# A graph-attention and attention block on Trainium2: W_out in three fp32r passes, attention probabilities normalised on DVE

## The diff under test

W_out and the activated features (h) are each split into an fp32r hi part (ScalarE) and a lo part (VectorE), and the product takes three fp32r matmuls per 128 features. The probabilities of the second attention are multiplied by the reciprocal sums on VectorE before they are transposed, in two halves; the spread, the two transposes per graph and their read-out are gone, and the read-out of the product moves to ScalarE. The value bias is no longer added to v: one small product bv times Wo is added to the output bias once. W_heads is loaded and split in three column chunks in place of four heads, the first lo part on VectorE. W_out lands in the buffer of x, which is loaded after it is split. Rings XT, WH, EM, V, Y3 and FIN lose one buffer each. The two order tables and the bank table are all new; FILL has 8 + 2 + 1 dummy products at the start, and 3 late ones, for 9 + 4 + 2 + 2.

```diff
 FILL = {
-    ("spread_a", 0): 9,
-    ("features0", 0): 4,
-    ("features0", 1): 2,
-    ("features2", 0): 2,
+    ("spread_a", 0): 8,
+    ("features0", 0): 2,
+    ("features2", 0): 1,
+    ("out_projection", 4): 3,
 }
...
-        R_XT, R_WH, R_E1, R_P1T, R_EM, R_E2, R_P2T, R_GAT = 5, 5, 3, 2, 3, 3, 2, 4
-        R_GT, R_HID, R_Y1, R_X1T, R_QK, R_V, R_E3, R_P3T, R_AT, R_Y3, R_FIN = 2, 2, 4, 2, 2, 3, 3, 2, 2, 3, 3
+        R_HT = 2
+        R_XT, R_WH, R_E1, R_P1T, R_EM, R_E2, R_P2T, R_GAT = 4, 4, 3, 2, 2, 3, 2, 4
+        R_GT, R_HID, R_Y1, R_X1T, R_QK, R_V, R_E3, R_P3T, R_AT, R_Y3, R_FIN = 2, 2, 4, 2, 2, 2, 3, 2, 2, 2, 2
...
             def features_out(g, half):
...
                 for t in range(half * HALF, half * HALF + HALF):
-                    last = mm(dst, em[g % R_EM][:, t, :], wout[:, t, :], start=(t == 0), stop=(t == HT - 1))
+                    mm(dst, hi[:, t, :], wout_lo[:, t, :], start=(t == 0), stop=False)
+                    mm(dst, hi[:, t, :], wout_hi[:, t, :], start=False, stop=False)
+                    last = mm(dst, lo[:, t, :], wout_hi[:, t, :], start=False, stop=(t == HT - 1))
...
+            def value_bias(_):
...
+                for k in range(KT):
+                    last = mm(dst, bvc[:, k:k + 1].to_broadcast([128, 128]), ffn_w[:, 2, k, :], start=(k == 0),
+                              stop=(k == KT - 1))
...
             def transpose_p3(g, half):
-                pe.wait_ge(s_nb3, 2 * g + half + 1)
-                for r in (2 * half, 2 * half + 1):
-                    pe.wait_ge(*read_out(f"sc{r}", g))
+                pe.wait_ge(s_p3, 2 * g + half + 1)
...
-            def broadcast_r3(g):
-                pe.wait_ge(s_r3wide, g + 1)
-                dst = take("rb", g)
-                for t in range(KT):
-                    last = transpose(dst[:, t * N:(t + 1) * N],
-                                     r3_wide[g % R_AT][:, 4 * t:4 * t + 4, :].rearrange("p h d -> p (h d)"), ident)
-                last.then_inc(s_rbmm, 1)
...
+            def w_out_hi(q):
+                act.wait_ge(s_wout, 16)
+                part = slice(q * HT // 4, (q + 1) * HT // 4)
+                activation(wout_hi[:, part, 0:F], wout_in[:, part, :], ACT.Copy).then_inc(s_wouthi, 1)
+
+            def h_hi(g, b):
+                act.wait_ge(*read_out(f"h{b}", g))
+                wait(act, s_womm, g - R_HT + 1)
+                part = slice(HALF * b, HALF * (b + 1))
+                activation(ht_hi[g % R_HT][:, part, :], em[g % R_EM][:, part, :], ACT.Copy).then_inc(s_hhi, 1)
...
-            def spread_r3(g):
...
-            def rb_out(g):
...
+            def at_out(g):
+                act.wait_ge(s_atmm, g + 1)
+                wait(act, s_y3mm, g - R_AT + 1)
+                activation(at[g % R_AT][:, :, :], split_tile("at", g, KT), ACT.Copy).then_inc(bank_of("at", g), 1)
...
+            def w_out_lo(q):
+                part = slice(q * HT // 4, (q + 1) * HT // 4)
+                dve.wait_ge(s_wouthi, q + 1)
+                V.tensor_tensor(wout_lo[:, part, 0:F], wout_in[:, part, :], wout_hi[:, part, 0:F].bitcast(fp32),
+                                ALU.subtract).then_inc(s_woutlo, 1)
+
+            def h_lo(g, b):
+                part = slice(HALF * b, HALF * (b + 1))
+                dve.wait_ge(s_hhi, 2 * g + b + 1)
+                V.tensor_tensor(ht_lo[g % R_HT][:, part, :], em[g % R_EM][:, part, :],
+                                ht_hi[g % R_HT][:, part, :].bitcast(fp32), ALU.subtract).then_inc(s_hlo, 1)
...
-            def recip3(g):
-
-                for r in range(4):
+            def norm3(g, half):
+
+                part = slice(4 * half, 4 * half + 4)
+                for r in (2 * half, 2 * half + 1):
                     dve.wait_ge(*read_out(f"sc{r}", g))
-                V.reciprocal(r3[g][:, :], sum3[g][:, :]).then_inc(s_r3, 1)
+                V.reciprocal(r3[g][:, part], sum3[g][:, part]).then_inc(s_r3, 1)
+                dve.wait_ge(s_r3, 2 * g + half + 1)
+                V.tensor_tensor(e3[g % R_E3][:, part, :], e3[g % R_E3][:, part, :], per_head(r3[g][:, part]),
+                                ALU.mult).then_inc(s_p3, 1)
...
-            def at_norm(g):
...
```

More of the change, by code:

```diff
@@ L37 @@
-        ("out_projection", (153, 154, 157, 171, 174, 183, 190, 191)),
+        ("spread_a", (0, 1, 2, 5)),
[7 rows of a table added]
+        ("features_out_a", (33, 39, 48, 54, 69, 71, 91, 92)),
+        ("features_out_b", (35, 43, 50, 65, 70, 75, 97, 102)),
[3 rows of a table added]
+        ("transpose_gat", (67, 76, 86, 100, 107, 108, 117, 120)),
+        ("ffn_up", (85, 103, 110, 122)),
+        ("value_bias", (89,)),
+        ("ffn_down", (90, 94, 109, 114, 116, 118, 126, 127)),
+        ("transpose_x1", (104, 112, 123, 125, 133, 134, 147, 149)),
@@ L38 @@
+        ("keys", (119, 128, 140, 153)),
+        ("queries", (121, 131, 145, 158)),
[5 rows of a table added]
+        ("out_projection", (144, 151, 156, 166, 171, 181, 183, 184)),
     ],
     "scalar": [
-        ("x_hi", (0, 3, 9, 10, 13, 14, 16, 30)),
-        ("w_heads_hi", (1, 2, 5, 6)),
[10 rows of a table removed]
-        ("wo_out", (61, 62, 73, 100, 113, 120, 124, 138)),
[3 rows of a table removed]
[L56 to L59, removed]
@@ L60 @@
-        ("x1t_hi_out", (135, 136, 143, 146, 164, 166, 171, 175)),
-        ("k_out", (140, 151, 169, 183)),
-        ("q_out", (148, 154, 172, 184)),
[4 rows of a table removed]
-        ("rb_out", (163, 165, 173, 185, 186, 192, 201, 202)),
+        ("x_hi", (0, 2, 6, 7, 20, 22, 27, 31)),
+        ("w_heads_hi", (1, 3, 4)),
+        ("wh_out0", (5, 9, 13, 15, 48, 53, 82, 83)),
+        ("wh_out1", (8, 10, 11, 12, 77, 78, 100, 102)),
+        ("w_out_hi", (14, 16, 17, 18)),
[10 rows of a table added]
+        ("wo_out", (52, 79, 80, 101, 108, 118, 146, 152)),
[3 rows of a table added]
@@ new lines @@
+        ("exp_gat", (94, 110, 123, 142, 147, 148, 161, 164)),
+        ("attn_hi", (111, 114, 115)),
+        ("gt_out", (124, 125, 133, 149, 155, 156, 165, 167)),
+        ("hidden_out", (132, 153, 160, 169)),
+        ("x1t_hi_out", (158, 163, 170, 171, 178, 179, 191, 193)),
+        ("k_out", (166, 173, 185, 196)),
+        ("q_out", (168, 177, 194, 202)),
+        ("exp3a", (172, 181, 187, 195, 199, 205, 211, 213)),
+        ("v_out", (174, 176, 183, 189, 206, 208, 215, 217)),
+        ("exp3b", (175, 182, 188, 198, 201, 207, 212, 214)),
@@ L99 @@
-        ("at_norm", (160, 167, 189, 208, 209, 227, 238, 240)),
[4 rows of a table removed]
-        ("final_norm", (196, 197, 202, 224, 229, 239, 249, 250)),
+        ("w_low0", (2,)),
+        ("fold_heads", (4, 5, 9, 10)),
+        ("masks", (7,)),
+        ("w_out_lo", (11, 12, 13, 14)),
+        ("max1", (17, 19, 24, 29, 32, 42, 48, 51)),
+        ("fold_out", (18, 21, 23, 25)),
+        ("normalise1", (20, 22, 37, 40, 43, 54, 68, 69)),
+        ("elu1a", (26, 35, 44, 49, 58, 61, 76, 78)),
+        ("fold_out_split", (27,)),
[3 rows of a table added]
@@ L105 @@
+        ("late_masks", (41,)),
[8 rows of a table added]
+        ("bias_sum", (92,)),
[15 rows of a table added]
+        ("final_norm", (213, 214, 232, 236, 250, 257, 264, 265)),
     ],
     "gpsimd": [
[L107 to L110, removed]
[4 rows of a table removed]
+        ("w_low1", (0,)),
+        ("w_low2", (1,)),
+        ("x_beta", (2, 6, 10, 14, 20, 23, 25, 28)),
+        ("gat_b2", (3, 5, 9, 12, 17, 19, 24, 29)),
+        ("attn_lo", (4, 7, 8)),
[4 rows of a table added]
@@ L118 @@
 BANKS = {
[11 rows of a table removed]
-    "gat": (7, 7, 0, 3, 7, 1, 3, 4),
[13 rows of a table removed]
-    "hid": (5, 4, 4, 6),
-    "k": (7, 6, 1, 2),
-    "q": (6, 4, 3, 5),
[11 rows of a table added]
+    "gat": (4, 3, 0, 0, 5, 3, 6, 1),
[13 rows of a table added]
+    "hid": (7, 6, 2, 4),
+    "k": (0, 3, 7, 6),
+    "q": (5, 1, 6, 0),
 }
@@ L165 @@
     "values3": ("v",),
+    "value_bias": ("bv",),
     "scores3": ("sc0", "sc1", "sc2", "sc3"),
@@ L214, in gat_then_attention_kernel @@
     KT = F // 128
-    GH = w_heads.shape[0]
+    GH = 4
     HF = GH * F
@@ L242, in sem @@
             return ctx.enter_context(nc.semaphore(name))
-        R_XT, R_WH, R_E1, R_P1T, R_EM, R_E2, R_P2T, R_GAT = 5, 5, 3, 2, 3, 3, 2, 4
-        R_GT, R_HID, R_Y1, R_X1T, R_QK, R_V, R_E3, R_P3T, R_AT, R_Y3, R_FIN = 2, 2, 4, 2, 2, 3, 3, 2, 2, 3, 3
-        const = sb("const", [128, 128 + 3 * KT])
+        R_HT = 2
+        R_XT, R_WH, R_E1, R_P1T, R_EM, R_E2, R_P2T, R_GAT = 4, 4, 3, 2, 2, 3, 2, 4
+        R_GT, R_HID, R_Y1, R_X1T, R_QK, R_V, R_E3, R_P3T, R_AT, R_Y3, R_FIN = 2, 2, 4, 2, 2, 2, 3, 2, 2, 2, 2
+        const = sb("const", [128, 128 + 4 * KT])
         ident = const[:, 0:128]
         cols = const[:, 128:].rearrange("p (b t) -> p b t", t=KT)
-        b1c, bqc, bkc = (cols[:, i, :] for i in range(3))
+        b1c, bqc, bkc, bvc = (cols[:, i, :] for i in range(4))
         bqs = sb("bqs", [128, KT])
@@ L258, in gat_then_attention_kernel @@
```

(136 more changed lines are left out.)

58 lines of the change are left out of this document (15 added, 43 removed), and 168 rows, old and new, of tables (BANKS, PROGRAM).

## What the kernel has to compute

```
h   = elu(gat_heads(x, adj, W_heads, a_heads))      # 4 heads of 256 -> 1024 features
out = gat_heads(h, adj, W_out, a_out)               # h @ W_out: 1024 -> 256
out = elu(out)
y   = relu(out @ w1 + b1) @ w2 + b2 + out
y   = layernorm(y) * gamma + beta
x   = layernorm(x + y)
q, k, v = x @ Wq.T + bq, x @ Wk.T + bk, x @ Wv.T + bv      # 8 heads of 32
attn = softmax(where(adj == 0, -inf, q @ k.T / sqrt(32)))
x   = layernorm(x + (attn @ v) @ Wo.T + bo)
# gat_heads: e = leaky_relu(f1[n] + f2[m]), masked softmax over m, times W h
```

## Baseline

| | before |
|---|---|
| median of 3 runs | 172.27 us (172.04 to 173.03) |
| the profiled execution, its own time | 171.6 us |
| its span, slowest core (all: 169.1 to 170.0) | 170.0 us |
| busy PE / PEld | 158.7 (93%) / 134.7 us (79%) |
| busy ACT / DVE / POOL | 119.3 (70%) / 109.4 (64%) / 40.3 us (24%) |
| granted TensorE clock of the cores | 0.992 to 1.000 |
| chain that ended last | PE 75%, DVE 9%, issue 8% |

### Profiler output for the unedited kernel

How to read it: one execution, slowest core, us unless ns; L and a number is a source line. 1 busy time by engine, 2 the same in 40 slices (tenths; PEclk the granted TensorE clock), 3 DMA queues, 4 the chain that set the end, 5 groups by cost and what they waited for, 6 DMA issues and landing times.

```text
span 170.0 us, 4554 instructions; the slowest of 8 cores (169.1 to 170.0 us)
## 1 busy us (share of the span) xinstructions
PE 158.7 (93%) x1177; PEld 134.7 (79%) x1177; DVE 109.4 (64%) x336; ACT 119.3 (70%) x417; POOL 40.3 (24%) x59
## 2 busy tenths in 40 slices
PE   5998999999999999999999899999899999998770
PEld 2577999999888889898888789798779778786640
DVE  1697249952576246339804973797998895779673
ACT  3344688999999999686525936577929959948700
POOL 0335000000000250622230774444422121011002
PEclk9999999999999999999999999999999999999997
DMA  3999997000000000000000000000000002000101
GB/s 110 245 308 251 301 190 224 0 4 0 2 0 4 2 0 6 0 0 0 4 0 0 4 0 6 0 0 0 6 0 6 0 2 96 0 6 31 37 31 62
DMA packets 4888, 8.22 MB, mean 48 GB/s; under 512 B 448, under 2 KB 3072, under 8 KB 4736
## 3 DMA queue, kind: packets, MB, share of 16 engines
q1 hardware_dynamic: 4496, 7.73, 16.0%
q10 hardware_dynamic: 368, 0.20, 0.7%
HBM read 6.89 MB, written 1.05 MB: 47 GB/s over the span
## 4 chain that ended last, share of the span: by engine, by line
PE 75%; DVE 9%; issue 8%; ACT 3%; POOL 2%; ACTq 1%; DVEq 1%; POOLq 0%
PE psum L506 17%; PE psum L494 8%; PE psum L449 4%; PE psum L442 4%; PE psum L445 4%; PE psum L643 3%; PE psum L615 3%; PE psum L543 3%; PE psum L552 2%; PE psum L635 2%; PE psum L474 2%; PE psum L482 2%; PE psum L571 2%; PE psum L527 2%; PE psum L573 2%
## 5 line engine op out<-in xcount | busy, mean ns | idle before, releaser
L506 PE MATMUL psum<-wout,em_all 128*128 128x258 f32 x128 | 30.0, 382 | 0.5 <-DVE em_all L941 0.5
L506 PEld LDWEIGHTS psum<-wout,em_all 128*128 128x128 f32 x128 | 23.5, 190 | 3.8 <-issue 0.7
L1116 POOL TENSOR_TENSOR rstd<-ve,neg_half 128x1 f32<-128x1 f32 x24 | 14.1, 591 | 51.7 <-DVE ve L972 51.6
L808 ACT ACTIVATE e_all<-psum,nb 128x128 f32<-128x128 f32 x64 | 22.7, 385 | 4.2 <-DVE nb L1024 4.2
L494 PE MATMUL psum<-p1t,wh 128*128 128x128 f32 x128 | 15.7, 276 | 0.1
L494 PEld LDWEIGHTS psum<-p1t,wh 128*128 128x128 f32 x128 | 15.0, 192 | 0.8 <-issue 0.6
L684 ACT ACTIVATE wh<-psum 128x344 f32<-128x344 f32 x24 | 10.5, 468 | 6.3 <-PE psum L449 6.3
L941 DVE SCALAR_TENSOR_TENSOR em_all<-em_all,psum 128x512 f32<-128x512 f32 x16 | 10.6, 682 | 6.3 <-ACT em_all L723 6.2
L808 ACT ACTIVATION_READ_ACCUMULATOR e_all<-psum,nb 128x1 f32 x64 | 14.4, 225 | 0.0
L442 PE MATMUL psum<-w_hi,xt_hi 128*128 128x344 f32 x48 | 13.3, 358 | 0.0
L701 ACT ACTIVATE e<-e,nm 128x128 f32<-128x128 f32 x32 | 12.6, 437 | 0.0
(11 more groups left out here) (130 smaller groups left out, 402.4 us busy)
## 6 DMA issues: line engine op xcount, KB each, us to landing
em_all<-w_heads SPq DMA_DIRECT2D x4, 256.0 KB, 5.9
wout<-w_out SPq DMA_DIRECT2D x1, 1024.0 KB, 10.9
xn<-x SPq DMA_DIRECT2D x1, 1024.0 KB, 18.2
out<-fin SPq DMA_DIRECT2D x8, 128.0 KB, 1.7
ffn_w<-w_ffn SPq DMA_DIRECT2D x1, 768.0 KB, 12.5
xt<-x_t SPq DMA_DIRECT2D x1, 512.0 KB, 7.6
gt<-w_attn SPq DMA_DIRECT2D x2, 256.0 KB, 11.7
row<-rows SPq DMA_DIRECT2D x1, 384.0 KB, 15.7
```

What stands on the lines that cost most here:

```text
L506: last = mm(dst, em[g % R_EM][:, t, :], wout[:, t, :], start=(t == 0), stop=(t == HT - 1))
L808: last = activation(e3[g % R_E3][:, i, :], tile(f"sc{r}", g)[:, t * N:(t + 1) * N], ACT.Exp, bias=nb3[g][:, i:i + 1], accum_out=sum3[g][:, ...
L1116: P.tensor_tensor(rstd[i][g][:, :], ve[i][g][:, :], neg_half[:, :], ALU.pow).then_inc(s_rstd[i], 1)
```

## On the chip

Run time went up by 0.64%.

| | before | after |
|---|---|---|
| median of 9 runs each | 172.50 us (172.04 to 173.03) | 173.46 us (173.10 to 174.30) |
| ratio after / before | | 1.0064, 95% interval 1.0036 to 1.0092 |
| the profiled execution | 171.6 us | 173.66 us |
| its span, slowest core (fastest) | 170.0 (169.1) us | 172.1 (168.1) us |
| busy PE / PEld | 158.7 / 134.7 us | 156.4 / 134.7 us |

The change made the kernel 0.6% slower. The first thing to look at is the list of cores of the profiled execution after the change: the span of each core and its mean granted TensorE clock.

What follows compares the result with a forecast made beforehand. TensorE was taken to bound the kernel: 172.3 us less about 7.6 (W_out 4.9, transposes 2.4, dummies 0.7, bias product giving back 0.4) plus 2 of new gaps gives 166.7 us, range 163.0 to 170.0.

Steps and rivals of the forecast that it cites:

- new gaps: On TensorE: 2 us of new pauses, from ScalarE nearly full up to 45 us, longer chains per graph and shorter rings.
- 4.9 less 2: W_out product: three fp32r passes save 76 ns on each of 64 matmuls, 4.9 us, less 2 us of TensorE gaps.
- the rest of the change: Everything but W_out on TensorE: transposes 2.4 us and dummies 0.7 us saved, bias product 0.4 us given back; 2.7 us gain.
- The price of a pass: W_out product on TensorE: an fp32r pass takes 0.12 us, three about 0.36 us, against 436 ns for the fp32 matmul.
- TensorE as the bound: Whole kernel: what leaves TensorE leaves the time if ScalarE and VectorE keep up; totals about 132 and 130 against 150 us.
- The reciprocals' transposes: Second attention on TensorE: removing them saves at most 0.37 us a graph, some 2.4 us over 8 graphs.
- the bias product: Added product on TensorE for the value bias: gives back 0.4 us of the saving.
- The 0.7 us for the dummies: Start: three of 17 dummy products go, 0.455 us each, only if weights come sooner; counted as 0.7 us saved.
- The normalisation: Tail: a 693 ns VectorE product stands ahead of the last transposes, where the spread and its transposes leave; about even.
- The dummies at the start: Start on TensorE: fewer dummy products counted as a saving of work, 0.7 us, with no term for the clock.
- The way to slower: From 30 to 100 us: ScalarE, loaded with copies of h, bounds; TensorE waits 1.2 us per graph, 174 us; slower 0.06.

## Afterwards

### Why the prediction was wrong

The forecast was 166.7 us, 5.6 us faster: about 7.6 us of work leaves TensorE, and 2 us come back as new gaps. The kernel took 173.46 us, 1.0 us slower than the 172.50 us of before.

**The main cause.** The work did leave TensorE, 6.7 us of it on a core that lost no clock. But 5.0 us came back as pauses, over half of them hidden in what the profile shows as busy (busy time fell by only 3.9 us), and 0.7 us more behind the last matmul. And the start lost TensorE's clock on seven of the eight cores of the profiled execution, which costs the slowest core of eight, and so the time, 2.1 us. With 8 more dummy products in the changed kernel, and nothing else, no core fell to the half clock and the time was 171.34 us (0.9942 of before, 0.9919 to 0.9964), so the dummies and the clock alone turn a gain of 0.6% into a loss of 0.6%. With the copies and subtractions of the split left out as well, the three passes kept and the activated h in four buffers for two, the time was 168.53 us: that work and the short ring cost 2.4 to 2.8 us.

The miss of 6.8 us falls into three parts by the runs, to within 0.1 us: 2.1 us of clock that the forecast did not have, 1.4 us on W_out (1.5 us gained where 4.9 less 2 were forecast), and 3.2 us on the rest of the change (0.5 us lost where 2.7 were to be gained).

**The price of a pass: right.** Three fp32r passes over 258 columns were put at 0.36 us against 0.436 us for the fp32 matmul. Twelve passes took 1.44 us, so three took 0.36. The Trainium skill, "FP8 and Floating Point Precision", section "TensorE Precision Notes", counts a true fp32 product as four passes. By that rule three passes would cost, as an estimate, three quarters of the fp32 matmul; the trace shows 0.36 of 0.436 us, 83%, so the rule alone would have promised more than the chip gave.

**TensorE as the bound: the step that failed.** The forecast took a saved microsecond on TensorE as a saved microsecond of time, with 2 us off for gaps, because no other engine's total reached TensorE's (it had about 132 us for ScalarE and 130 for VectorE, whose own terms give 127, against 150; 128.1 and 128.3 us were measured). Totals were the wrong view. ScalarE was already busy for 23.24 of 25 us up to 45 us before the change, and got the copies of h in the stretch from 38 to 93 us, where it is then busy nearly without a pause (58.3 of 60 us from 30 to 90 us on a core that lost no clock, 50.0 before). The engines run in a fixed order, so each late piece can hold TensorE for a moment. Measured by putting W_out back to fp32 without any of the split, the three passes with their split are worth 1.5 us, where the forecast's sum had 4.9 less its 2 us of gaps. With the split's work left out and four buffers for two, the passes are worth 4.0 us over that same fp32 kernel: TensorE's time does count, and the work and the ring that the passes bring took 2.5 us of it. That ScalarE's time alone is to blame is not shown: with its 16 copies gone and VectorE writing the hi part into the two-deep ring, the time was 172.01 us, 0.7 us above the run with dummies alone, with new waits of 1.8 us and 1.4 us around that ring. Nor does the chain that ended last show it: ScalarE's share of it went from 3% to 32%, and back to 8% with 8 dummies more and the same work on ScalarE. What is shown is that ScalarE's and VectorE's part of the split, with the two-deep ring, costs 2.4 to 2.8 us.

**The reciprocals' transposes, put at 2.4 us, and the bias product at 0.4: mis-sized.** At their steady step 16 transposes are 1.7 us (109 ns each). The bias product is four fp32 instructions at 216 ns, 0.9 us, since an fp32 matmul is two. The 0.7 us for the dummies was no gain at all, and the price of 0.455 us for each was read on the slowest core while it ran at half the clock. Four of them, on core 7 of the kernel before and then on its core 5:

```profile
7.98 1.89 PE L428 MATMUL psum<-ones 128*128 128x512 bf16 x4
...
7.11 1.04 PE L428 MATMUL psum<-ones 128*128 128x512 bf16 x4
```

They step by 0.43 us on core 7 and by 0.22 us on core 5. Together the forecast had 2.7 us for everything but W_out; with W_out back in fp32 and the extra dummies the kernel took 172.82 us, 0.5 us more than the kernel before timed beside it.

**The normalisation, taken as even in the tail and free elsewhere: a term put at nothing.** On VectorE it costs 1.2 to 1.6 us: left out, the kernel took 169.73 us, and on one core the pauses fell by 1.8 us after 90 us and stayed as they were before. With the 0.7, 0.5 and 0.7 us above it comes to the 3.2 us that are missing there, though no run shows that these add up.

**The dummies at the start, counted only as work: the step that was missing.** The forecast asked whether weights come sooner, and not what TensorE's clock does while it waits. On the slowest core TensorE stood for 1.28 us ahead of the first product with W_heads, the granted clock went to the 1.2 GHz level, and pairs of matmuls took 0.57 us in place of 0.31 until 18.9 us. The Trainium skill says of the clock in "TensorE: Matmul & The Clock Gate", section "Part 1: The HAM clock gate": "the default state is throttled, and activity releases the throttle". The trace agrees: with the 8 dummies added, no core's record shows the half clock there, from the first record at 4.9 to 6.4 us up to 165 us. The time is that of the slowest of eight cores, and this is where it shows: the slowest ended at 171.5 to 172.7 us in each of seven runs, the fastest at 167.7 to 168.9. The kernel before with the same fewer dummies also ran at half the clock on seven cores, but at the latest up to 14 us, and took 172.38 us, no more than before; so it is the dummies together with the new start that cost the time.

**The way to slower.** The forecast's way to a slower kernel was ScalarE as the bound between 30 and 100 us, with TensorE waiting 1.2 us in each of 8 graphs, 174 us in all, at a chance of 0.06. That 174 lies near the measured 173.46 us is luck. The pauses are 5.0 us and not 9.6, the clock's 2.1 us was not in it, and that ScalarE bounds the stretch is not shown: the kernel without the copies was no faster.

Open are the split of the 2.4 to 2.8 us between ScalarE, VectorE and the ring of two buffers, why the stretch behind the last matmul grew, what a new order for the same work would give, and which part of the new start lets the clock fall for so long.

### What to carry to other kernels

When work moves from the busiest engine to others, look at each of them in the stretch where the work lands, and at the length of the chain, not at totals: here 6.7 us left TensorE and 5.0 us came back in pauses, over half of which busy time doesn't show. Compare the start-to-start step of matmuls with their steady one to find them. Don't read a bound off the chain that ended last when two engines are nearly full: here 8 dummies turned its shares over. Treat dummy products at the start as part of the clock, and judge them by the slowest of all cores: 8 more of them made this kernel 2.1 us faster.

### What the runs showed of the hardware that I had not expected

- A pause of 1.28 us near 7 us, followed by two shorter ones, left one core at half the granted clock up to 18.9 us, although TensorE worked without a gap from 12.3 us on. Under the same program one core kept the full clock (core 5, span 168.1 us).
- A core's first clock record can come late (17.9 us on core 0), and the printed clock is then 1.00 over a stretch in which pairs of matmuls took 0.57 us. The slowest core of the kernel before does the same: its four dummies at 8 us step by 0.43 us, and its first record is at 10.6 us.
- A subtraction of 128x512 elements on VectorE took 748 ns on average, but 682 to 693 ns in 14 of 16 cases; the other two (1.1 and 1.2 us, from 82.5 to 84.8 us on core 5) ran beside two GpSimd instructions of 128x256, one of which took 1.18 us where most of its kind took 0.73. That the two slow each other is not shown. ScalarE's copies took 620 to 730 ns, the weight tile's copy before the change 632.
